# Gated cross-attention and feed-forward on one core: input loads, statistics and splits placed in other slots

## The diff under test

The load of a batch is divided into a load of x and a load of the context; from the fifth batch on, x is issued a step sooner. The statistics of the input move from slot 2 to slot 4. GpSimd's memsets of the third ring buffer wait for the first split maxima. In step 7 the first half of the maxima (batch `B - 2`) is stored by ScalarE's queue in place of SyncE's. The split of the second pair moves from slot 0 of step 9 to slot 5 of step 8, on ScalarE and on VectorE.

```diff
--- before.py
+++ after.py
@@ -324,10 +324,13 @@
 
         @block.sync
         def _(sp):
-            def load(at):
+            def load_x(at):
 
                 sp.dma_start(x_in[:, at.n(), :, :],
                              x[at.n(), :, :].rearrange("(t p) d -> p t d", p=P)).then_inc(x_loaded[at.base], 16)
+
+            def load_context(at):
+
                 if at.base >= 2:
                     sp.wait_ge(c_tp_ready, at.back(2).count(1, 1))
                 sp.dma_start(c_in[:, at.u, :, :],
@@ -370,12 +373,15 @@
 
             def store_max(at, half):
 
+                if at.base == B - 2 and half == 0:
+                    return
                 sp.wait_ge(max_t_copied, at.count(2, half + 1))
                 for i in range(2):
                     sp.dma_start(q_st[at.ring][MAX_ROWS[i]:P:GROUP_ROWS, half * (HC // 2):(half + 1) * (HC // 2), :].bitcast(FP32),
                                  max_t[half][i * HC * TC:(i + 1) * HC * TC, :].bitcast(FP32)).then_inc(max_stored[half], 16)
 
-            load(At(0))
+            load_x(At(0))
+            load_context(At(0))
 
             for i, bias in enumerate((bq, bk)):
                 for c in range(C):
@@ -384,7 +390,8 @@
             for c in range(C):
                 sp.dma_start(bv_col[:, c:c + 1], bv[c * P:(c + 1) * P].rearrange("(p a) -> p a", a=1),
                              allow_slow_non_contiguous=True).then_inc(bias_in, 16)
-            load(At(1))
+            load_x(At(1))
+            load_context(At(1))
             for w, i in ((wv, 2), (wo, 3)):
                 sp.dma_start(w_raw[:, i, :, :], w.rearrange("(c p) i -> p c i", p=P)).then_inc(weight_in[i], 16)
 
@@ -395,7 +402,8 @@
                 sp.dma_start(gw1_sb[:, :, :], gw1.rearrange("(c p) i -> p c i", p=P)).then_inc(params_in, 16)
                 sp.dma_start(gw2_sb[:, :], gw2).then_inc(params_in, 16)
 
-            load(At(2))
+            load_x(At(2))
+            load_context(At(2))
             for o in range(C):
                 stack_queries(At(0), (o,))
                 stack_keys(At(0), (o,))
@@ -406,15 +414,19 @@
                 if c:
                     store_max(c, 1)
                 if st.base == 1:
-                    load(At(3))
+                    load_x(At(3))
+                    load_context(At(3))
                     stack_queries(At(1), (0,))
                     stack_keys(At(1), (0,))
                     store_max(b, 0)
                     stack_queries(At(1), (1,))
                     stack_keys(At(1), (1,))
+                    load_x(At(4))
                 if n:
                     if n.base + 2 < B:
-                        load(At(n.base + 2))
+                        load_context(At(n.base + 2))
+                    if n.base + 3 < B:
+                        load_x(At(n.base + 3))
                     stack_keys(n, range(C))
                     stack_queries(n, range(C))
                 if b and st.base > 1:
@@ -565,6 +577,7 @@
                     normalize_input(At(2))
                     low_second(0, o_n, q_hi, q_lo, q_lo_done)
                     low_second(1, x_b, k_hi, k_lo, k_lo_done)
+                    pool.wait_ge(max_parts_done, 1)
                     fill_stacks(2)
                 if st.base + 2 < B:
                     n = At(st.base + 2)
@@ -1123,6 +1136,11 @@
                 if at.base >= 1:
                     act.wait_ge(max_stored[half], at.count(MAX_STORED, 0))
                 nc.scalar.copy(max_t[half][:, :], max_bank(at, use)[0:2 * HC * TC, 0:P]).then_inc(max_t_copied, 1)
+                if at.base == B - 2 and half == 0:
+                    act.wait_ge(max_t_copied, at.count(2, 1))
+                    for i in range(2):
+                        act.dma_start(q_st[at.ring][MAX_ROWS[i]:P:GROUP_ROWS, 0:HC // 2, :].bitcast(FP32),
+                                      max_t[0][i * HC * TC:(i + 1) * HC * TC, :].bitcast(FP32)).then_inc(max_stored[0], 16)
 
             def copy_outputs(at, half):
                 act.wait_ge(pv_done, at.count(8, 4 * half + 4))
@@ -1208,9 +1226,9 @@
                             split_hi(0)
                         if j in FIRST_PRODUCTS:
                             copy_uv(0, FIRST_PRODUCTS.index(j))
+                        if j == 5:
+                            split_hi(1)
                     if st.base == LAST:
-                        if j == 0:
-                            split_hi(1)
                         if 1 <= j < 1 + TP:
                             copy_uv(1, j - 1)
                         if j == 5:
@@ -1472,11 +1490,10 @@
                         if st.base == 2:
                             dve.wait_ge(q_lo_done, 4)
                         low_q(At(st.base))
-                    if j == 2:
-                        if d:
-                            norm_outputs(d, 1)
-                        if 1 < st.base and st.base + 2 < B:
-                            input_statistics(At(st.base + 2))
+                    if j == 2 and d:
+                        norm_outputs(d, 1)
+                    if j == 4 and 1 < st.base and st.base + 2 < B:
+                        input_statistics(At(st.base + 2))
                     if j == 3 and a and st.base > 1:
                         split_context(a)
                     if j == 4 and d:
@@ -1494,7 +1511,7 @@
                         split_w1(2 * (st.base - 3) + 1)
                     if st.base == B and j == 1:
                         split_lo(0)
-                    if st.base == LAST and j == 0:
+                    if st.base == B and j == 5:
                         split_lo(1)
                     if st.base == LAST and j == 5:
                         split_lo(2)
```

## What the kernel has to compute

```python
x = x + tanh(g_xattn) * xattn(layernorm(x), ctx, ctx)     # softmax(q k^T / 4) v, 16 heads, then Wo
y = layernorm(x)
gf = global_net(y.mean(over rows))                        # 256 -> 128 -> 64 -> 1
out = y
for _ in range(3):
    tf = coupling_net(out)                                # 256 -> 256 -> 128 -> 64 -> 1
    coupling = 0.1 + r * ((0.7 * gf + 0.3 * tf) - 0.5) * 2
    out = out + coupling * twist(out)                     # quarters of the row swapped and negated
x = x + tanh(g_ffn) * out
```

## Baseline

| what | value |
|---|---|
| time, median of 3 (all) | 267.09 us (267.13, 267.09, 264.93) |
| profiled execution, its time | 266.65 us |
| profiled execution, its span | 264.8 us |
| TensorE matmul (PE) busy | 241.6 us, 91% |
| VectorE (DVE) busy | 191.8 us, 72% |
| ScalarE (ACT) busy | 169.2 us, 64% |
| GpSimd (POOL) busy | 126.3 us, 48% |
| PE's share of the chain that ended last | 64% |
| DVE's share of that chain | 20% |

### One profiled run, no edit

The page is one execution under the profiler, slowest core; times in us unless marked ns, Lnnn a source line. Parts: engine busy times, 40 slices in busy tenths (PEclk is TensorE's granted clock), DMA queues, the critical chain, the costliest instruction groups (busy, mean ns, idle before and its releaser), DMA issues.

```text
span 264.8 us, 5753 instructions
## 1 busy us (share of the span) xinstructions
PE 241.6 (91%) x1970; PEld 170.6 (64%) x1970; DVE 191.8 (72%) x478; ACT 169.2 (64%) x362; POOL 126.3 (48%) x194
## 2 busy tenths in 40 slices
PE   7789878999999999999999899989999898999970
PEld 7677555776777776777776566646675666565540
DVE  5599965689988978987988966731411429998876
ACT  2455554567677677677676767677675546656764
POOL 5999939225075075070070240193093699991002
PEclk9999997999999999999999999999999999999995
DMA  5974355325125225115015000000000000000044
GB/s 159 287 242 149 127 176 169 87 82 201 45 72 191 68 64 201 63 45 180 24 63 184 5 2 5 0 6 0 2 1 0 0 2 0 1 0 4 0 156 162
DMA packets 24726, 21.37 MB, mean 81 GB/s; under 512 B 3850, under 2 KB 24666, under 8 KB 24698
## 3 DMA queue, kind: packets, MB, share of 16 engines
q1 hardware_dynamic: 23162, 19.95, 23.0%
q10 hardware_dynamic: 1008, 0.92, 1.0%
q0 software_dynamic: 528, 0.14, 0.4%
HBM read 5.97 MB, written 2.10 MB: 30 GB/s over the span
## 4 chain that ended last, share of the span: by engine, by line
PE 64%; DVE 20%; ACT 5%; DVEq 3%; issue 3%; DMA 2%; ACTq 1%; SPq 0%; POOL 0%; POOLq 0%
PE bank L633 19%; PE bank L737 10%; PE bank L668 10%; PE bank L787 8%; PE bank L627 5%; PE bank L676 4%; DVE mixed L1590 4%; DVE neg_max L1361 3%; PE bank L764 3%; DVE x L1555 2%; DMA x_in<-in_x_dram 2%; PE bank L955 2%; PE bank L816 1%; DVE uv L1578 1%; DVE k_lo L1427 1%
## 5 line engine op out<-in xcount | busy, mean ns | idle before, releaser
L1361 DVE TENSOR_REDUCE neg_max<-bank 128x2 f32<-128x512 f32 x128 | 81.7, 680 | 16.2 <-PE bank L668 16.2
L1157 ACT ACTIVATE probs<-bank 128x512 f32<-128x512 f32 x128 | 70.0, 600 | 20.6 <-PE bank L676 20.4
L668 PE MATMUL bank<-k_st,q_st 63*128 63x256 f32 x256 | 47.6, 311 | 5.1 <-DVE neg_max L1361 3.4
L676 PE MATMUL bank<-q_st,k_st 64*128 64x256 f32 x256 | 47.7, 313 | 0.0
L668 PEld LDWEIGHTS bank<-k_st,q_st 63*128 63x128 f32 x256 | 33.2, 186 | 19.7 <-issue 11.5
L501 POOL TENSOR_TENSOR var_eps<-mean_var_all,eps 128x2 f32<-128x2 f32 x8 | 1.6, 203 | 84.4 <-DVE mean_var_all L1404 84.4
L737 PE MATMUL bank<-probs,v_sl 128*32 128x256 f32 x512 | 35.1, 393 | 0.0
L676 PEld LDWEIGHTS bank<-q_st,k_st 64*128 64x128 f32 x256 | 32.9, 186 | 2.5 <-issue 2.4
L816 PE MATMUL bank<-v_sl,w_sb 128*128 128x512 f32 x48 | 23.6, 614 | 0.5 <-ACT v_sl L1064 0.5
L547 POOL TENSOR_SCALAR xr<-x,mean_var_all,rstd_all 128x256 f32<-128x256 f32 x16 | 22.4, 1405 | 0.0
L737 PEld LDWEIGHTS bank<-probs,v_sl 128*32 128x32 f32 x512 | 13.5, 110 | 10.4 <-issue 0.7
(11 more groups left out here) (203 smaller groups left out, 520.1 us busy)
## 6 DMA issues: line engine op xcount, KB each, us to landing
q_st<-q_hi SPq DMA_DIRECT2D x32, 128.0 KB, 2.3
k_st<-k_hi SPq DMA_DIRECT2D x30, 128.0 KB, 2.2
x_in<-in_x_dram SPq DMA_DIRECT2D x8, 256.0 KB, 2.9
c_in<-in_ctx_dram SPq DMA_DIRECT2D x8, 256.0 KB, 3.3
q_st<-q_lo SPq DMA_DIRECT2D x16, 128.0 KB, 2.1
k_st<-k_lo SPq DMA_DIRECT2D x16, 128.0 KB, 2.1
out_dram<-x SPq DMA_DIRECT2D x4, 256.0 KB, 2.2
out_dram<-x SPq DMA_DIRECT2D x7, 128.0 KB, 1.8
```

The lines of the kernel that those rows point to most:

```text
L668: return nc.tensor.matmul(psum[:, t * S:(t + 1) * S], q_st[b.ring][rows, j, t * P:(t + 1) * P], k_st[b.ring][rows, j, :], start=True, stop ...
L676: return nc.tensor.matmul(st_bank[e][:, i * S:(i + 1) * S], k_st[c.ring][rows, 2 * g + i, t * P:(t + 1) * P], q_st[c.ring][rows, 2 * g + i ...
L1157: nc.scalar.activation(probs[:, j % 4, 2 * e_row:2 * e_row + 2, :].rearrange("p i s -> p (i s)"), st_bank[e_row][:, :], ACT.Exp, scale=DK ...
L1361: nc.vector.tensor_reduce(neg_max[:, j // 4, i, j % 4, :], max_psum(b, j, i)[:, :].rearrange("p (t s) -> p t s", t=TC), AX.X, ALU.max, neg ...
```

## Forecast, written ahead of the run

The prediction took TensorE, busy for 91% of the span, to bound the kernel where the change acts. Its terms summed as 267.1 - 1.9 - 1.4 - 0.7 + 0.4 = 263.5 us, range 261.5 to 266.3.

## On the chip

The kernel now needs 1.3% less time.

The kernel after takes 262.52 us (median of 6, 261.96 to 262.70); the kernel before, in the same series, 265.73 us (median of 6, 264.57 to 267.13). The ratio is 0.9867, 95% interval 0.9834 to 0.9900. The six times before form two groups, 264.57 to 264.93 and 266.53 to 267.13 us, and their median lies in the gap, where no run lies. The profiled execution after took 261.96 us, the shortest of its six, with a span of 260.2 us, 4.6 us less than the span of 264.8 us before; it is set against a profiled execution before that took 266.65 us and so belongs to the longer group.

The account below looks back on a forecast made before the run.

Parts of the forecast that it names:

- The wait in step 2: Second step, slot 2: VectorE waits for the fifth batch's late x, TensorE stands idle; the change should remove 1.93 us.
- The low clock behind it: Products with the values after that idle stretch run at granted clock 0.7; about 1.4 us should go with the wait.
- Steps 3 to 5: Later steps: VectorE only shifts a microsecond between slots and TensorE hardly waits there; counted as nothing.
- The second pair's split: Head of the last step: TensorE waited up to 0.9 us for the second pair's parts; 0.7 us gain counted.
- What stands against it: Two transfers issued by ScalarE (0.63 and 0.87 us) and splits in a fuller step, mostly in slack; 0.4 us cost.
- The memsets: GpSimd's memsets start less than a microsecond later and cost nothing.

## Review

### Why the prediction came out right, and where it was off

Forecast were 263.5 us with a range of 261.5 to 266.3; the kernel took 262.52 us. The sign and the main cause were right: the fifth batch's x came late, VectorE stood 1.79 us for it in slot 2 of step 2, and TensorE stood 1.93 us behind VectorE's maxima. The main cause of the measured outcome is that this wait is gone, and with it the low clock that followed it in most executions: with the statistics of the input moved from slot 2 to slot 4, and nothing else, the kernel took 262.37 us against 266.48 us before, as much as the whole change gives (the gain of the second pair's split and the cost of ScalarE's transfers come on top there and nearly cancel).

- **The wait in step 2, forecast at 1.9 us.** In executions at the full clock, step 2 is 1.62 us shorter without it (21.98 to 20.36 us). The mechanism was right, the size a little high. It is one of two parts, though: SyncE issued the load at 33.43 us, behind a store of the maxima, and it then took 4.62 us to land, where the median of the eight loads of x is 2.9 us. With 2.9 us it would have landed at 36.3 us (an estimate), just as VectorE came to it (its maxima ahead of the statistics ended at 36.3 us); why it took longer was not tested. The prediction credited the earlier load and the later statistics together. The runs showed that for this step either is enough: it lasts 20.36 us with the statistics moved alone and 20.29 us with the loads moved alone. With both it lasts 20.36 us, so beside the later statistics the earlier load is worth nothing measurable.
- **The low clock behind it, forecast at 1.4 us.** It costs 1.56 us where it comes (step 2 of two executions with nearly the same wait, 23.54 against 21.98 us). What the prediction did not see is that it comes only in some executions of the kernel before: 12 of 18 in one series had a mean granted clock of 0.982 to 0.987, six had 0.988 to 0.990. The profiled execution was one of the low ones, and the three times known then (264.93, 267.09 and 267.13 us) were already the two groups. The Trainium skill (page "TensorE: Matmul & The Clock Gate", section "Part 1: The HAM clock gate") says that TensorE's clock has two levels, 1.2 and 2.4 GHz, and that an idle TensorE falls back to the lower one. The trace agrees in that the granted clock was 0.50 behind the wait, the lower level, and the same products took 1.93 us there and 1.07 us later; but a wait of 1.84 us was followed by the low level in no part of that step in one execution, and one of 1.93 us was in another.
- **Steps 3 to 5, counted as nothing.** This is the step that failed: the prediction held that VectorE only shifts a microsecond from one slot to another there and that TensorE hardly waits. Each of these steps became shorter, 1.09 us in all. With the loads moved alone, statistics left in slot 2, they kept their length (59.45 us, before 59.44); with the statistics moved alone they took 58.38 us. In slot 2 the statistics stood ahead of maxima that TensorE waited for; in slot 4 VectorE has slack. The waits of about 0.24 us that looked too small to count come once in every step, and each goes with 0.45 us: so much longer did TensorE take from the products ahead of it to those behind it.
- **The second pair's split, forecast at 0.7 us.** Moved alone it made the stretch from step 8 into step 9 1.16 us shorter, and the kernel took 265.16 us against 266.48 us. The prediction took the listed wait of 0.86 us and rounded it down. The wait cost more than the row says: from TensorE's transposes ahead of it to the product behind it 1.48 us passed before and 0.38 us after.
- **What stands against it, forecast at 0.4 us.** It is 0.82 us, all of it from one place: ScalarE needs 1.78 us to issue the two transfers of the maxima in step 7, the next exponentials start late, and TensorE waits 0.55 us for them; its next products with the values come 0.86 us late. With these transfers put back into SyncE's program the kernel took 261.43 us against 262.52 us. The Trainium skill (page "DMA: Bandwidth & Descriptors", section "Issuing engines are not separate DMA queues") says that starting transfers on several engines saves only the time that the sequencer needs to initiate them, and calls that time usually small relative to the transfer itself. The trace agrees that there was no more than this to gain: SyncE needs 1.14 us for the same two transfers, at a place where TensorE hardly stands longer for it (0.79 us before the first scores of step 8, against 0.74 us). How long the two transfers themselves took no row shows. The splits, for which the 0.4 us also stood, cost nothing that shows: the stretch that holds them became 1.11 us shorter, as much as passed less at the place that they left (1.10 us).
- **The memsets, counted as nothing.** GpSimd started them at 23.14 us after and at 23.13 us before. They were not run by themselves.

In sum: at the low clock, -1.62 - 1.56 - 1.09 - 1.11 + 0.82 = -4.56 us, as the two spans differ; against an execution before that keeps the full clock the first, third, fourth and fifth terms are left, -3.0 us. By the runs the median after, 262.52 us, lies 4.6 us under the median of the longer group before (267.09 us) and 2.4 us under that of the shorter one (264.90 us); the sums rest on single profiled executions, 266.65 and 261.96 us, which stand for their groups to about half a microsecond. The difference of the medians, 265.73 - 262.52 = 3.2 us, is that of no pair of executions: it depends on how many of the runs before fell into either group.

The forecast of 263.5 us lies 1.0 us over the measured 262.52 us. The terms give it: the wait was 0.3 us smaller than forecast, the clock 0.2 us, the steps 1.1 us, the split 0.4 us and the cost 0.4 us larger, which is 0.3 - 0.2 - 1.1 - 0.4 + 0.4 = -1.0 us. The sum started from 267.1 us, a median of three that lay in the longer group, and all five terms are those of an execution of that group. That it closes so well is in part luck: from the later median of 265.73 us the same five measured terms would give 261.2 us. It is luck too that the errors cancel in part: the clock, the steps and the split gave 1.7 us more than forecast, the wait gave less and the transfers cost more, 0.7 us together.

### What to carry to other kernels

When a wait for an input stands in front of work that another engine needs, first ask whether the consumer can be placed later in its own program: that took the wait away and gave 0.24 to 0.46 us in each of the three later steps besides (the consumer's own work is 1.0 us), and an earlier load gave only the first. Compare the length of each step between the two traces and not only the listed waits: a wait of 0.24 us recurred in three steps here, and each such wait went with 0.45 us between the products around it. A transfer moved to a second engine's queue costs that engine its issue time (1.78 us of ScalarE here), so it belongs on an engine that has nothing waiting behind it. When the times of a kernel fall into two groups, say from which group the forecast starts.

### What the runs showed of the hardware

The kernel before has two groups of times, 264.5 to 265.4 and 265.9 to 267.2 us, set apart by the mean granted clock (0.988 to 0.990 and 0.982 to 0.987); behind an idle stretch of nearly the same length (1.84 and 1.93 us) the granted clock of the 8 us around it was 1.00 in one execution and 0.79 in another, at a price of 1.56 us. In the latter it was 1.00 up to 40 us, while TensorE stood idle, fell only when the products had resumed, and was 0.50 (1.2 GHz) from 40.5 to 43.5 us. Removing the idle stretch removed the spread as well: 264.57 to 267.13 us before, 261.96 to 262.70 us after. What decides in one execution whether the clock falls was not tested. Two transfers of 8 KB each took ScalarE 1.78 us to issue in step 7 and SyncE 1.14 us; why they differ was not tested either.
